# Gated attention: four PSUM banks for the projections' ring, two for scores, keys and states

## What was changed

The ring of projections gets a fourth bank and the ring of scores, keys and states loses its third, so that its six uses in a unit alternate between two banks. The scores of chunks 0 to 3 come first, in the two banks. The fifth chunk's scores come after the first two uses in `extra1`, and wait until DVE has taken the first pair's scores (`probs_ready` 3u + 1). The turned keys of the first head then wait for the second pair's scores to be taken, those of the second head for the fifth chunk's; before, they waited for the first and the second pair's. The states go to the second bank behind the turned keys of the first head.

```diff
--- before.py
+++ after.py
@@ -107,7 +107,7 @@
     WIDE = 4 * DK + 2 * DV
     WV = PAIRS * WIDE
     COL = {"q0": 0, "q1": DK, "k0": 2 * DK, "k1": 3 * DK, "g": 4 * DK}
-    NY, NPJ, NTS = 3, 3, 3
+    NY, NPJ, NTS = 3, 4, 2
     SPLITS = 2 + PAIRS
 
     def extra1(u):
@@ -925,42 +925,48 @@
                                            [t[s % 2][:, kc, first:first + n] for t in (x_hi, x_lo)], kc == 0, kc == KC - 1)
                     last.then_inc(pj_full, 1)
 
-                def scores(u):
+                def score_pair(u, n):
+
+                    size = 2 if n < 2 else 1
+                    bank = ts[n % NTS]
+                    for h in two:
+                        for c in range(size):
+                            at = slice((2 * n + c) * CH, (2 * n + c + 1) * CH)
+                            o = (h * size + c) * CH
+                            last = nc.tensor.matmul(bank[0:CH, o:o + CH], key_t[:, h, at], query_t[u % 2][:, h, at], start=True, stop=True)
+                    last.then_inc(ts_full, 1)
+
+                def first_scores(u):
                     for part in "AB":
                         wait_taken(pe, ("proj", u, "k1", part))
                         wait_taken(pe, ("proj", u, "q0", part))
                         wait_taken(pe, ("proj", u, "q1", part))
-                    for n in range(3):
-                        size = 2 if n < 2 else 1
-                        if u > 0:
-                            if n < 2:
-                                pe.wait_ge(key_ready, 2 * u - 1 + n)
-                            else:
-                                pe.wait_ge(state_ready, u)
-                        bank = ts[n]
-                        for h in two:
-                            for c in range(size):
-                                at = slice((2 * n + c) * CH, (2 * n + c + 1) * CH)
-                                o = (h * size + c) * CH
-                                last = nc.tensor.matmul(bank[0:CH, o:o + CH], key_t[:, h, at], query_t[u % 2][:, h, at], start=True, stop=True)
-                        last.then_inc(ts_full, 1)
+                    if u > 0:
+                        pe.wait_ge(key_ready, 2 * u)
+                    score_pair(u, 0)
+                    if u > 0:
+                        pe.wait_ge(state_ready, u)
+                    score_pair(u, 1)
+
+                def last_scores(u):
+                    pe.wait_ge(probs_ready, 3 * u + 1)
+                    score_pair(u, 2)
 
                 def turn_keys(u):
                     for h in two:
-                        pe.wait_ge(probs_ready, 3 * u + h + 1)
-                        bank = ts[h]
+                        pe.wait_ge(probs_ready, 3 * u + h + 2)
+                        bank = ts[(3 + h) % NTS]
                         for c in range(NCH - 1):
                             last = nc.tensor.transpose(bank[0:CH, c * DK:(c + 1) * DK], key_t[:, h, c * CH:(c + 1) * CH], m.ident[:])
                         last.then_inc(ts_full, 1)
 
                 def add_states(u):
-                    pe.wait_ge(probs_ready, 3 * u + 3)
                     pe.wait_ge(key_ready, 2 * u + 2)
                     pe.wait_ge(value_dec_ready, u + 1)
                     for c in range(NCH - 1):
                         for h in two:
                             o = c * 2 * DV + h * DV
-                            last = nc.tensor.matmul(ts[2][:, o:o + DV], key[:, h, c], value_dec[:, c, h], start=True, stop=True)
+                            last = nc.tensor.matmul(ts[5 % NTS][:, o:o + DV], key[:, h, c], value_dec[:, c, h], start=True, stop=True)
                     last.then_inc(ts_full, 1)
 
                 def attend(u):
@@ -985,8 +991,11 @@
                 for use in START:
                     do(use)
                 for u in range(U):
-                    scores(u)
-                    for use in extra1(u):
+                    first_scores(u)
+                    for use in extra1(u)[0:2]:
+                        do(use)
+                    last_scores(u)
+                    for use in extra1(u)[2:]:
                         do(use)
                     turn_keys(u)
                     for use in key_projections(u):
```

## What the kernel has to compute

```python
q = (x @ Wq).reshape(B, S, H, DK)              # H 8, DK 128
k = (x @ Wk).reshape(B, S, H, DK) * DK ** (-0.5)
v = (x @ Wv).reshape(B, S, H, DV)              # DV 64
alpha = jax.nn.sigmoid((x @ Wg + bg) / GATE_NORM)

def step(state, inp):
    qt, kt, vt, at = inp
    state = at[..., None, None] * state + kt[..., None] * vt[:, :, None, :]
    out_t = jnp.einsum('bhk,bhkv->bhv', qt, state)
    return (state, out_t)
...
og = jax.nn.sigmoid(x @ Wog)
return out * og @ Wo
```

## Where the time went without the edit

| what | value |
|---|---|
| median of 3 runs | 916.58 us (916.54 to 918.48) |
| the profiled execution's own time | 923.46 us |
| span of its trace | 921.7 us |
| PE busy | 754.9 us (82%) |
| DVE busy | 572.2 us (62%) |
| ACT busy | 419.6 us (46%) |
| POOL (GpSimd) busy | 294.5 us (32%) |
| PE busy in the stretch 105 to 125 us, a part of the front stage | 20.00 of 20 us |
| PE busy from 145 to 165 us and from 225 to 245 us | 15.92 us each |

### Its profile

The page is one execution under the profiler, slowest core; times in us unless marked ns, Lnnn a source line. Parts: engine busy times, 40 slices in busy tenths (PEclk is TensorE's granted clock), DMA queues, the critical chain, the costliest instruction groups (busy, mean ns, idle before and its releaser), DMA issues. The chain is left out here.

```text
span 921.7 us, 15354 instructions
## 1 busy us (share of the span) xinstructions
PE 754.9 (82%) x5434; PEld 680.1 (74%) x5434; DVE 572.2 (62%) x1330; ACT 419.6 (46%) x793; POOL 294.5 (32%) x230
## 2 busy tenths in 40 slices
PE   4687898999899999745269999994179992999997
PEld 2476797998899998735159999994168881788884
DVE  5434555456446555231859999994578862677775
ACT  2574345444453533075046666662466643433330
POOL 2224221122022212032067778653776100400110
PEclk9798899999899999655579999998599997899999
DMA  5224211120102110096022232322422004200000
GB/s 154 73 55 113 48 33 30 21 51 25 26 2 51 26 25 1 1 298 212 0 57 85 79 89 72 91 60 83 114 69 74 26 26 151 73 20 18 18 21 16
DMA packets 50949, 57.38 MB, mean 62 GB/s; under 512 B 11491, under 2 KB 41283, under 8 KB 50747
## 3 DMA queue, kind: packets, MB, share of 16 engines
q1 hardware_dynamic: 43719, 45.02, 17.1%
q0 software_dynamic: 4960, 11.07, 4.6%
q10 hardware_dynamic: 2196, 0.31, 0.2%
HBM read 42.86 MB, written 13.38 MB: 61 GB/s over the span
## 5 line engine op out<-in xcount | busy, mean ns | idle before, releaser
L73 PE MATMUL front_pj<-front_x_hi,front_w_lo 128*128 128x330 f32 (+1 forms) x320 | 99.3, 310 | 3.3 <-ACT front_key_t L511 1.5
L74 PE MATMUL front_pj<-front_x_lo,front_w_hi 128*128 128x330 f32 (+1 forms) x320 | 95.9, 300 | 0.0
L75 PE MATMUL front_pj<-front_x_hi,front_w_hi 128*128 128x330 f32 (+1 forms) x320 | 95.7, 299 | 0.0
L1465 DVE TENSOR_TENSOR ffn_hid_lo<-h,ffn_hid_hi 128x512 fp32r<-128x512 f32 x50 | 83.0, 1700 | 0.0
L1321 POOL TENSOR_TENSOR ffn_w_lo<-ffn_raw,ffn_w_hi 128x1024 fp32r<-128x1024 f32 x25 | 62.6, 2505 | 40.2 <-ACT ffn_w_hi L1384 25.8
L432 POOL TENSOR_TENSOR front_scratch<-front_query_t,h 128x1100 f32<-128x1100 f32 x16 | 40.5, 2532 | 100.5 <-PE front_att L979 100.5
L1313 POOL DMA_INDIRECT ffn_arena<-y_dram,ffn_gate_source x50 | 56.2, 1123 | 42.9 <-DVE ffn_gate_source L1211 31.2
L2296 DVE SCALAR_TENSOR_TENSOR ffn_acc<-ffn_ob,ffn_gate_cw,ffn_acc 128x256 f32<-128x256 f32 (+1 forms) x126 | 60.9, 483 | 11.8 <-PE ffn_ob L75 8.0
L73 PEld LDWEIGHTS front_pj<-front_x_hi,front_w_lo 128*128 128x128 f32 x320 | 62.5, 195 | 5.3 <-ACT front_key_t L511 2.4
L73 PE MATMUL ffn_ob<-ffn_w_hi,ffn_hid_lo 128*128 128x256 f32 x200 | 58.0, 290 | 7.8 <-POOL ffn_w_lo L1321 3.8
L74 PEld LDWEIGHTS front_pj<-front_x_lo,front_w_hi 128*128 128x128 f32 x320 | 62.4, 195 | 0.2
(11 more groups left out here) (324 smaller groups left out, 2234.0 us busy)
## 6 DMA issues: line engine op xcount, KB each, us to landing
h<-decay_rows_dram SPq DMA_DIRECT2D x16, 550.0 KB, 4.9
ffn_raw<-in_L_ffn_W SPq DMA_DIRECT2D x16, 512.0 KB, 7.8
places_dram<-ffn_arena SPq DMA_DIRECT2D x25, 256.0 KB
y_dram<-ffn_arena SPq DMA_DIRECT2D x4, 550.0 KB
y_dram<-rows SPq DMA_DIRECT2D x4, 550.0 KB
ffn_raw<-in_L_ffn_expert_w SPq DMA_DIRECT2D x8, 256.0 KB, 5.5
ffn_h_rows<-y_dram SPq DMA_DIRECT2D x5, 384.0 KB, 7.5
out<-ffn_out SPq DMA_DIRECT2D x14, 128.0 KB
```

What stands on the lines that cost most here:

```text
L73: nc.tensor.matmul(out, w_lo, x_hi, start=first, stop=False)
L74: nc.tensor.matmul(out, w_hi, x_lo, start=False, stop=False)
L75: return nc.tensor.matmul(out, w_hi, x_hi, start=False, stop=last)
L1465: nc.vector.tensor_tensor(hid_lo[i % 2][:, at], hid[i % 2][:, at], hid_hi[i % 2][:, at].bitcast(F32), ALU.subtract).then_inc(lo_done, 1)
```

## Timing with the edit

New time over old: 1.0035, so close to no change.

The changed kernel takes 920.81 us (median of 20 runs, 917.87 to 926.22) where the kernel before takes 916.56 us (median of 20 runs beside it, 914.92 to 923.38). The ratio is 1.0035, with a 95% interval of 1.0023 to 1.0047: slower by 3.2 us (2.1 to 4.3) by that ratio, while the two medians lie 4.25 us apart.

A forecast was written before the change was run, and what follows sets the result against it. TensorE was taken to bound the front stage; 7.5 us of added waits less 3 us gained made 4.5 us, discounted to about 3 us slower: 919.5 us, between 915.0 and 922.5.

The forecast's parts named there:

- Three units with two value products, 0.9 us each: Attention units: TensorE idles 0.9 us before the fifth chunk's scores, behind one value product instead of two; 2.7 us in all.
- 0.6 us each in eight units where little lies between scores and keys: First keys wait one multiply more and the fifth scores run after the wait; 4.8 us in all.
- The whole cost, 7.5 us: Front stage: 2.7 us in three units plus 4.8 us in eight, from the tighter ring of scores.
- The fourth bank's gain, 3 us: Front stage: removed eviction waits, 0.7 us for token tiles, 1.5 us for keys, about 0.8 us before the first unit.
- The 0.7 us counted for the token tiles: Of 5.0 us waiting for the tiles' low parts, only 0.7 us gained, as the fifth chunk's scores now wait there too.
- 1.5 us for the keys: TensorE's eviction waits for keys in the front stage, 1.5 us, which the fourth projection bank removes.
- The 0.8 us ahead of the first unit: Before the first attention unit: about 0.8 us gained from the fourth projection bank.
- The discount from 4.5 to 3 us: Front stage: net loss of 4.5 us cut to about 3 us, as later waits may take up some delay.
- The strongest way to the other side: Fourth bank removes all 6.5 us of eviction waits, half of 7.5 us is absorbed: about 913.5 us; faster given 0.20.

## Afterwards

### Why the prediction was right

The main cause: with two banks for scores, keys and states, the tensor engine has to wait for VectorE to take the first scores, and VectorE takes them late, because the previous unit's low part comes first. That is the gated attention less its rounded high part, which ScalarE makes; it costs VectorE 0.73 us of waiting for the high part and then 2.0 us of work in most units. The waits for the probabilities rose from 3.7 us in 5 places to 12.4 us in 13, the front stage ended 3.95 us later, and the kernel became slower by a ratio of 1.0035 (1.0023 to 1.0047), 3.2 us.

The attention works through 16 units (4 samples, 4 pairs of heads), numbered 0 to 15; a unit's length is read between the starts of VectorE's gating (the attention times the gate) in it and in the unit before. In units 2, 3, 6, 7 and 10 to 14 TensorE ran at its full clock in every trace, and a fourth projection bank changes next to nothing: the two banks cost 5.31 us there with three projection banks and 5.25 us with four. With the low part moved behind the probabilities, in the kernel before and in the changed one, 1.42 us of the 5.25 remained. About three quarters of the cost is thus VectorE's lateness; what makes up the rest stays open.

The prediction was 919.5 us, slower by about 3 us; measured were 920.81 us against 916.56. Point by point:

- **Three units with two value products, 0.9 us each: right.** The fifth scores stand behind one product instead of two, and the unit read from the timeline idled 0.69 us there; these units became longer by 0.93 to 0.94 us. With the second product put ahead of the fifth scores again they gained 0.68 us each.
- **0.6 us each in eight units where little lies between scores and keys (0, 1, 5, 9 and 12 to 15): right in the last sample, about right in two more.** The last four units lost 0.56 to 0.60 us each. With two banks for the scores but only three for the projections, units 5 and 9 lost 0.44 us each; in the changed kernel the fourth bank turned them into a gain of 0.55 us each. Unit 1 lost 1.46 us with three projection banks and 0.96 us with four, but the granted clock of TensorE differed there (0.84 and 0.79, against 0.81 before). Unit 0 can't be judged, since the time at which it ends varies between executions.
- **The whole cost, 7.5 us: about right where it can be judged.** With the fourth projection bank left unused the eleven units at full clock (2, 3, 5 to 7, 9 to 14) lost 6.19 us, for which the prediction had counted 5.7 us; it had left out the fourth units of three samples (0.72 us). Over all units it measured 10.3 us, but the remaining 4.15 us lie in units 1, 4, 8 and 15, where TensorE ran in part at the lower clock. Of units 4 and 8, which the prediction left out, unit 8 lost 0.40 us at like clocks (0.87 and 0.88); unit 4 lost 1.68 us while its clock went from 0.93 to 0.88.
- **The fourth bank's gain, 3 us: of the right kind, its size not settled.** It measured 5.2 us between the first gating and the last, of which 2.0 us lie in units 5 and 9 at full clock, 0.76 us in unit 8 at like clocks, and nearly all of the rest in units 1 and 4, whose clocks differ. The 0.7 us counted for the token tiles (the next sample's tokens, turned and split in units 4 and 8) were right as the net of the change in units 4 and 8 (-0.53 us, at the same clocks), and for the reason given: in each the wait of 2.5 us for the tiles' low parts is gone, and a wait of 1.9 us for the probabilities stands in its place. The prediction allowed 1.5 us for the keys in three places, and units 5 and 9 alone gave 2.0 us; the wait list of the kernel before shows only 0.6 us of idling in unit 5 for the ring, and why a ring place more gave more than that stays open. The 0.8 us ahead of the first unit are not settled, as the first gating came between 81.6 and 87.5 us in the seven traces.
- **The discount from 4.5 to 3 us, because later waits would absorb some: not shown.** The net over the units was 5.13 us, 4.14 us of it at full clock. The front stage still ended 3.95 us later; the 1.18 us between are the first gating, 1.03 us earlier, which varies, and a stretch behind the last gating that was 0.15 us shorter. The 3.2 us by the ratio fit the discounted sum, the 4.25 us between the medians the sum without the discount, so that the closeness to 3 us owes something to luck.
- **The strongest way to the other side, that the fourth bank lets the tensor engine run ahead of evictions: half true.** It does so, by at most 5.2 us, but against it stood a cost of 10.3 us, not half of 7.5.
- **The new order itself costs nothing that the units show.** With the fifth chunk's scores moved but kept in a third bank the units took 0.39 us more, the eleven at full clock 0.04 us, and the time ratio was 1.0006 (0.9978 to 1.0034).

### What to carry to other kernels

Count a bank by when its reader comes, not by how long the reading takes: the probabilities are 1.4 us of VectorE work, but they begin more than 3 us after the scores do, and a ring one bank shorter exposes that delay. When banks are moved from one ring to another, measure both halves by leaving a bank unused; in the eleven units at full clock a gain of 2 us and a cost of 6 us hid behind a net of 4. And compare stretches at the same granted clock: two units of the same work and the same kernel took 26.04 us at 0.93 and 27.04 us at 0.87. The Trainium skill's page "Perfetto Trace Analysis", section "Matmuls", advises to rotate independent groups through different PSUM banks so that an eviction overlaps the next group's matmuls. The traces agree: in unit 6 the scores ran without a wait in three banks, and with two the fifth chunk's waited 0.69 us. They add that the rotation has to cover the time until the evicting engine arrives, here more than 3 us.

### What the runs showed of the hardware

The low part that makes VectorE late takes 2.00 to 2.02 us in twelve units of the kernel before and 0.73 us in four, the last among them: the same instruction on the same shape. What differs is GpSimd, whose product for the next queries is released by the same attention matmuls and reads its two operands from SBUF meanwhile. In the four short cases no such product was running. The timeline of the kernel before, around the end of unit 3 and the last two units (start, duration, engine and line):

```profile
148.66 0.73 DVE L751 TENSOR_TENSOR front_mixed_lo<-front_mixed,front_mixed_hi 128x550 fp32r<-128x550 f32 x1 [1.50 <-ACT front_mixed_hi L613]
...
363.53 2.52 POOL L432 TENSOR_TENSOR front_scratch<-front_query_t,h 128x1100 f32<-128x1100 f32 x1 [4.10 <-PE front_att L979]
...
364.64 2.00 DVE L751 TENSOR_TENSOR front_mixed_lo<-front_mixed,front_mixed_hi 128x550 fp32r<-128x550 f32 x1 [0.73 <-ACT front_mixed_hi L613]
...
379.35 0.73 DVE L751 TENSOR_TENSOR front_mixed_lo<-front_mixed,front_mixed_hi 128x550 fp32r<-128x550 f32 x1 [0.73 <-ACT front_mixed_hi L613]
```

GpSimd's product ends at 366.05 us, and the low part ends 0.59 us later, as if it had run only then; in all twelve units it ends 0.58 to 0.60 us after GpSimd's product. With the low part behind the probabilities in the changed kernel, and so behind GpSimd's product, it took 0.72 us in the units too, but for unit 1. There another GpSimd product, the low part of some weights, was running, and the low part of the attention again ended 0.59 us after it (GpSimd first, then DVE):

```profile
85.28 2.93 POOL L413 TENSOR_TENSOR front_w_lo<-front_value,front_w_hi 128x1280 fp32r<-128x1280 f32 x1 [12.78 <-ACT front_w_hi L461]
```

```profile
86.04 2.76 DVE L754 TENSOR_TENSOR front_mixed_lo<-front_mixed,front_mixed_hi 128x550 fp32r<-128x550 f32 x1
```

The Trainium skill's page "SBUF — State Buffer", section "Who interferes with whom", says that a VectorE instruction with two SBUF inputs contends with a GpSimd instruction that reads SBUF, that the ports which the two share are an exclusive lock, and that the order of issue decides who blocks. These rows agree: the instruction issued second ended a fixed time after the first. About 1.3 us of VectorE's lateness behind each of the twelve long low parts is therefore this wait, an estimate from 2.00 less 0.73. The probabilities, which take one input from PSUM, ran beside GpSimd's product in 1.29 us for two, where they otherwise took 1.13 us.

With the low part moved, the end of the stage became shorter as well: from the last gating to the next stage 11.4 us (368.44 to 379.88) instead of 14.1 us (377.73 to 391.86). The granted clock differs there; the kernel before first, then the changed kernel with the move (columns: stretch, its length, busy time of PE, its weight loads, DVE, ACT and POOL with counts, PEclk, DMA share, GB/s):

```profile
375.00:380.00 5.00, 3.32 (x36) 2.98 (x33) 1.53 (x3) 0.66 (x1) 0.00 (x0) 0.50 0.01 2
380.00:385.00 5.00, 4.77 (x22) 4.80 (x23) 0.51 (x2) 0.00 (x0) 0.00 (x0) 0.50 0.01 3
```

```profile
370.00:375.00 5.00, 4.06 (x34) 4.09 (x35) 1.57 (x3) 0.03 (x1) 0.00 (x0) 1.00 0.01 3
375.00:380.00 5.00, 3.24 (x28) 3.02 (x26) 1.39 (x4) 0.16 (x1) 0.16 (x4) 1.00 0.00 0
```

In the kernel before TensorE was busy for 2.50 us of the 5 from 365 to 370 us, fell to the lower of its levels (1.2 GHz, 0.50) and ran the first output products at it. With the move the clock fell too (0.57 from 366 to 370 us), but was back at 2.4 GHz when those products began. The kernel with three banks for the projections and two for the scores, where the low part was not moved, also had the clock back by then, and it also took 11.4 us from the last gating (387.39 us) to the next stage (398.83 us):

```profile
390.00:395.00 5.00, 5.00 (x43) 5.00 (x44) 1.26 (x3) 0.00 (x0) 0.00 (x0) 1.00 0.01 3
```

So the 2.7 us that the kernel with the move gains at the stage's end go with the clock; they lie outside the units and are no part of the cost of two banks.
